# Gate rows on VectorE, weight conversion on ScalarE, and spread projections in the first attention's levels

**Trace summary.** One profiled execution on the slowest core, in us unless ns is written; L12 is line 12 of the kernel. 1 busy time (PEld: TensorE's weight loads), 2 busy tenths in 40 slices (PEclk: granted clock), 3 DMA queues, 4 the chain that ended last, 5 costly groups with the idle time before them and its releaser, 6 DMA issues.

```text
span 582.8 us, 10514 instructions
## 1 busy us (share of the span) xinstructions
PE 484.1 (83%) x4053; PEld 329.8 (57%) x4053; DVE 354.9 (61%) x808; ACT 254.3 (44%) x481; POOL 243.4 (42%) x164
## 2 busy tenths in 40 slices
PE   0769899799898999795945329999999999999992
PEld 0523466564444545443424316878787878788782
DVE  4997878955669979887999803342525161524320
ACT  1798533114474574570613405353526252535330
POOL 4101104241342242441644760566573839393822
PEclk9896999799899999897777559999999999999997
DMA  8000000434400000000703228082726455361322
GB/s 267 7 1 2 2 1 10 153 119 164 148 1 0 2 0 2 0 1 12 270 9 109 93 91 281 25 213 73 163 89 145 133 102 163 72 172 18 39 27 27
DMA packets 37382, 46.71 MB, mean 80 GB/s; under 512 B 3041, under 2 KB 33378, under 8 KB 37346
## 3 DMA queue, kind: packets, MB, share of 16 engines
q1 hardware_dynamic: 30050, 36.72, 19.9%
q0 software_dynamic: 7296, 9.51, 8.8%
HBM read 28.63 MB, written 17.58 MB: 79 GB/s over the span
## 4 chain that ended last, share of the span: by engine, by line
PE 62%; DVE 22%; ACT 6%; POOL 4%; issue 4%; DMA 1%; SPq 0%; DVEq 0%; POOLq 0%
PE psum L922 57%; POOL xdisp L533 3%; DVE arena L1574 2%; DVE arena L1579 2%; PE psum L1294 2%; PE psum L1121 1%; PE psum L950 1%; DVE XNB L383 1%; DMA X<-in_x 1%; DVE arena L1576 1%; DVE arena L1584 1%; DVE st L1347 1%; DVE X L1608 1%; DVE arena L1586 1%; DVE arena L1485 1%
## 5 line engine op out<-in xcount | busy, mean ns | idle before, releaser
L922 PE MATMUL psum<-arena 128*128 128x256 f16 (+6 forms) x2680 | 251.4, 261 | 5.8 <-DVE arena L1483 2.4
L922 PEld LDWEIGHTS psum<-arena 128*128 128x128 f16 (+5 forms) x2680 | 189.9, 104 | 55.0 <-issue 10.9
L1786 DVE SCALAR_TENSOR_TENSOR arena<-psum,arena 128x320 f16<-128x320 f32 x128 | 62.9, 492 | 141.0 <-ACT arena L900 140.7
L559 POOL TENSOR_TENSOR arena<-arena 128x2048 f16<-128x2048 f32 x14 | 63.0, 4518 | 78.1 <-DVE arena L1797 78.1
L900 ACT ACTIVATE arena<-psum 128x320 f16<-128x320 f32 x128 | 56.0, 437 | 40.9 <-PE psum L922 37.4
L568 POOL DMA_INDIRECT out<-arena x40 | 62.3, 1558 | 23.3 <-ACT arena L909 13.7
L909 ACT ACTIVATE arena<-psum,arena 128x256 f32<-128x256 f32 x40 | 19.0, 474 | 84.4 <-PE psum L922 84.4
L500 POOL TENSOR_TENSOR arena<-arena 128x512 f16<-128x512 f32 (+1 forms) x24 | 27.9, 1171 | 53.5 <-ACT arena L786 53.5
L533 POOL DMA_INDIRECT xdisp<-arena x32 | 34.8, 1089 | 21.9 <-DVE arena L1688 13.2
L922 PE MATMUL psum<-downQ,arena 128*128 128x256 f16 x192 | 29.1, 303 | 7.5 <-DVE X L1608 5.5
L922 PE MATMUL psum<-w1H 128*128 128x256 f16 x126 | 20.7, 325 | 17.2 <-POOL ones L532 17.2
(11 more groups left out here) (212 smaller groups left out, 838.7 us busy)
## 6 DMA issues: line engine op xcount, KB each, us to landing
arena<-in_w SPq DMA_DIRECT2D x16, 1024.0 KB, 5.3
xdisp<-ZR SPq DMA_DIRECT2D x40, 130.0 KB, 1.9
arena<-xdisp SPq DMA_DIRECT2D x7, 650.0 KB, 5.4
X<-in_x SPq DMA_DIRECT2D x4, 512.0 KB, 7.4
out<-X SPq DMA_DIRECT2D x4, 512.0 KB, 7.1
WST<-in_downT SPq DMA_DIRECT2D x1, 768.0 KB, 4.8
WST<-in_wqkv SPq DMA_DIRECT2D x1, 768.0 KB, 4.3
WST<-in_gateT SPq DMA_DIRECT2D x1, 704.0 KB, 5.9
```

Of the source, the lines that this page charges most:

```text
L559: g(nc.gpsimd.tensor_tensor(lo[:, par], stage, hi[:, par], ALU.subtract), done)
L922: return nc.tensor.matmul(o, l, r, start=start, stop=stop)
L1786: v(V.scalar_tensor_tensor(FL[:, f, us], PS[2 + 2 * (f % 2) + u][:, 0:CW], 0.0, FH[:, f, us], ALU.max, ALU.subtract), fl_ready)
```

**Timings so far.**

| | us |
|---|---|
| median of 3 | 589.32 (587.72 to 600.14) |
| profiled execution | 585.07 |
| its span | 582.8 |

**Reference program.**

```python
shift = silu(causal_depthwise_conv(x, conv_w, conv_b))
r, k = split(shift @ in_proj_w.T)                      # 64 wide each
ch = sigmoid(x @ ch_gate_w0.T @ ch_gate_w1.T + ch_gate_b1)
u = ch * x                                             # the "gate rows"
mg = shift @ mem_gate_w.T + mem_gate_b
sel, tau = softplus(mg[..., :M]), sigmoid(mg[..., M:])
g = -sel * tau
k = k / max(norm(k), eps) * sel ** tau
S = exp(g_t)[..., None] * S + k_t[..., None] * u_t[:, None, :]   # scan over 1024 steps
o_t = SCALE * einsum('bm,bmd->bd', r_t, S)
...
W = (wq.astype(float32) - 128.0) * scale[:, None]      # feed-forward, integer weights
```

**Change tried.** VectorE multiplies gate rows 0 to 3 between the first half's last levels; GpSimd keeps rows 4 to 7. ScalarE converts the three integer weights (Identity with a bias of -128), one before the second half's logarithm, two behind gates 4 to 7. GpSimd's split of the float weights waits for the second half's scores. The second half's key and query projections go into banks 6 and 7 and stand between other products; ScalarE's squares of the second half move behind the first half's scores; the dummy matmuls between products 5, 6 and 7 become one group behind product 7, and the wait on e_u_ready (the exponential of the second half) goes.

```diff
-        PROJ_BANK = ((6, 7, 2, 3), (6, 7, 2, 3))
-        SS_BANK = (0, 2)
+        PROJ_BANK = ((6, 7, 2, 3), (6, 7, 6, 7))
+        SS_BANK = (0, 6)
...
@@ GpSimd
-            gate_rows(range(4))
-            gate_rows(range(4, NT // 2))
-
-            for n, (dst, cols) in enumerate(((gateQ, C * HID), (upQ, C * HID), (downQ, HM * D))):
-                pool.wait_ge(stage_in, 16 * (n + 1))
-                g(nc.gpsimd.tensor_scalar(dst[:, :, :].rearrange("p c n -> p (c n)"), WST[:, 0:cols].bitcast(I32),
-                                          -128.0, 1.0, ALU.add, ALU.mult), stage_used)
+            gate_rows(range(NT // 4, NT // 2))
+            pool.wait_ge(a_ready, 2)
...
@@ ScalarE
-                        act.wait_ge(u_ready, m - 3)
+                        act.wait_ge(u0_ready, m - 3)
...
                     exp_u(1)
-                    squares(1)
...
+            def weights_16(n):
+
+                dst, cols = ((gateQ, C * HID), (upQ, C * HID), (downQ, HM * D))[n]
+                if n == 0:
+                    act.wait_ge(offset_ready, 1)
+                act.wait_ge(stage_in, 16 * (n + 1))
+                a(nc.scalar.activation(dst[:, :, :].rearrange("p c n -> p (c n)"), WST[:, 0:cols].bitcast(I32),
+                                       ACT.Identity, bias=offset[:, 0:1]), stage_used)
+
             projections(1)
-            log_ss(1)
             place_wide(0)
             keys_turned(0)
             place_rest(0)
+            squares(1)
+            log_ss(1)
+            weights_16(0)
             exp_log()
             log_q(1)
             key_scale(1)
             gates(range(4, 8))
+            weights_16(1)
+            weights_16(2)
             place_wide(1)
...
@@ TensorE
             level_products(0, 0)
             level_products(0, 1)
+            level_products(0, 2)
+            pe.wait_ge(scores_read, 2)
             project(1, range(2, 3))
+            level_products(0, 3)
             pe.wait_ge(ch_ready, 1)
             input_gate(2)
-            level_products(0, 2)
+            pe.wait_ge(proj_ready, 1)
+            level_products(0, 4)
             project(1, range(3, 4))
-            square_sums(1)
-            level_products(0, 3)
+            level_products(0, 5)
             pe.wait_ge(ch_ready, 2)
             input_gate(3)
+            pe.wait_ge(rwdiag_ready, 1)
+            level_products(0, 6)
+            square_sums(1)
+            pe.wait_ge(ch_ready, 4)
+            level_products(0, 7)
             pe.wait_ge(proj_ready, 2)
-            pe.wait_ge(ssm_ready, 2)
-            pe.wait_ge(rwdiag_ready, 1)
-            level_products(0, 4)
-            pe.wait_ge(ch_ready, 4)
-            pe.wait_ge(e_u_ready, 2)
-            for n in range(5, len(LEVELS) + 1):
-                level_products(0, n)
-                keep_clock(6, 4)
+            keep_clock(7, 4)
...
-                pe.wait_ge(u_ready, NT // 4 * (h + 1))
+                pe.wait_ge(u_ready if h else u0_ready, NT // 4)
+                if not h:
+                    pe.wait_ge(ssm_ready, 2)
...
@@ VectorE
+            def gate_row(m):
+                n, q = divmod(m, CH // 2)
+                t0 = a_tiles(n)[2 * q]
+                rows = XN[:, t0:t0 + 2, :].rearrange("p t d -> p (t d)")
+                dve.wait_ge(ch_ready, m + 1)
+                v(V.tensor_tensor(rows, rows, GATES[m], ALU.mult), u0_ready)
...
                     level(h, n)
-                    if h == 0 and n == 3:
-                        guard_norm(1)
+                    if h == 0 and n >= 3:
+                        gate_row(n - 3)
...
+                if h == 0:
+                    guard_norm(1)
```

More of the change, by code:

```diff
@@ L290, in build @@
         ZR = sb("ZR", [P, TOPK * D])
+        offset = sb("offset", [P, 1])
         psum = ctx.enter_context(nc.psum_tensor("psum", [P, 8, 512], F32))
@@ L350, in build @@
         w1_high, w2_high = sem("w1_high"), sem("w2_high")
+        u0_ready, scores_read, offset_ready = sem("u0_ready"), sem("scores_read"), sem("offset_ready")
         wide_placed, windows_ready, a_rest, last_row = sem("wide_placed"), sem("windows_ready"), sem("a_rest"), sem("last_row")
@@ L471, in _ @@
             g(nc.gpsimd.tensor_tensor(b1L[:, :], b1_s[:, :], b1H[:, :], ALU.subtract), gate_w16)
+            g(nc.gpsimd.memset(offset[:, :], -128.0), offset_ready)
             def gate_rows(ms):
@@ L688, in signs @@
                     act.wait_ge(proj_ps, 4 * h + 2)
-                    a(nc.scalar.activation(TAU[:, cs], PS[7][:, :], ACT.Sigmoid, bias=warmth))
+                    a(nc.scalar.activation(TAU[:, cs], PS[7][:, :], ACT.Sigmoid, bias=warmth), scores_read)
                 if h == 0:
@@ L1085, in _ @@
                     pe.wait_ge(kt_ready, h)
-                else:
-                    pe.wait_ge(e_u_ready, 2)
                 for j in range(CH):
```

**Outcome.** Run time went down by 1.5%.

| | us |
|---|---|
| changed kernel, median of 4 | 578.73 (575.70 to 579.77) |
| its profiled execution, and the span of it | 577.98, 575.8 |
| kernel before, measured beside it | 588.52 |
| ratio to the kernel before | 0.9848, 95% interval 0.9811 to 0.9885 |

The kernel is 1.5% faster: 0.0152 x 588.5 = 8.9 us, with an interval of 6.8 to 11.1 us. One of the four executions of the kernel before, 600.14 us, was a slow one and is left out of the ratio. The span of the profiled executions fell by 7.0 us (582.8 to 575.8). That is less than 8.9 because the profiled execution of the kernel before, 585.07 us, was quicker than all the others measured beside it; the traces can account for the 7.0 us only.

A forecast was written before the change was run, and what follows sets the result against it. The prediction took TensorE to bound the first half's levels and VectorE the second's: 589.3 - 3.0 - 2.3 = 584.0 us, range 579.5 to 588.5, with 0.93 for within 2%.

The forecast's parts named there:

- In the first half's levels TensorE sets the pace; dropping the wait ahead of product 5 is worth 2.0 us.: First half: TensorE's chain has one hole, 1.99 us, waiting for the second half's exponential; removing that wait gains 2.0 us.
- The 3.0 us of the forecast: First half's levels: end 3.0 us sooner, 2.0 us from the dropped wait and 1.0 us from fewer dummy matmuls.
- Two groups of dummy matmuls fewer: 1.0 us.: Between TensorE's products: two dummy groups become one behind the last; one spans 0.98 us, and 1.0 us is counted.
- Squares are ready just before VectorE asks: ScalarE: second-half squares, some 3.5 us plus one conversion, move behind the first half's attention and still finish in time.
- The gate rows cost VectorE 0.69 us each, but it has slack there.: First half: four rows on VectorE cost about 0.69 us each, absorbed because it waited for products and no longer meets GpSimd's rows.
- Conversions off GpSimd give back 2 x 1.15 = 2.3 us.: Second half, VectorE's chain: two operations stretched from 0.43 to 1.58 and 1.57 us by GpSimd's conversions recover 2.3 us.
- The clock falls, or ScalarE's longer queue delays the second half: Strongest opposing case: lower TensorE clock or late second-half softplus costs over 5 us, some 592 us; slower by over 2%: 0.03.

**Why the prediction was right on the course, small on the size, and wrong in its first step.**

The time was forecast at 584.0 us, a gain of 5.3 us, faster but within 2%. It measured 578.73 us, 0.8 us below the forecast's lower end of 579.5; the ratio of 0.9848 applied to the 589.32 us of the forecast gives 580.4, inside it. The gain is 8.9 us (6.8 to 11.1).

**Main cause.** Two parts of the change carry it. Moving the integer conversions from GpSimd to ScalarE is worth about 4 us: with them back on GpSimd the kernel took 582.68 us and not 578.73, and by the ratios to the kernel before (0.9929 and 0.9848, whose intervals do not touch) it is 4.8 us. TensorE's new order of products and projections in the first half, together with moving ScalarE's squares behind the placing of the scores, is worth about 4.5 us (2.8 to 6.1): these alone took the kernel before to a ratio of 0.9924 (0.9896 to 0.9952).

**"In the first half's levels TensorE sets the pace; dropping the wait ahead of product 5 is worth 2.0 us."** This step failed. With only that wait taken away the hole was gone and the ratio was 0.999 (0.9965 to 1.0016), 0.6 us; its first half was 40.71 us long, against 40.00 before. VectorE and ScalarE were nearly as late as TensorE. In the kernel before, VectorE ended its key scaling at 73.2 us, half a microsecond ahead of product 7's end (73.7). With the wait gone it needed the same 19.0 us from its first level operation to there. It had waited 1.42 us for product 2, 0.33 us for the square sums and 0.71 us for product 4, since two projections, those sums and two gate inputs stood ahead of them. ScalarE had 3.7 us of squares and logarithm between the exponential and the placing of the scores. Taking away the wait and moving the squares still gave no gain clear of the noise (0.9989, 0.9969 to 1.0009). Only with the products placed ahead of the projections did VectorE finish sooner: 15.7 us from its first level operation to the end of the key scaling in the changed kernel (54.31 to 69.99), 19.0 us before (54.19 to 73.20), and 16.1 and 17.7 us in the two kernels that had the new order with gate rows 0 to 3 on GpSimd. The 3.0 us of the forecast came near the 3.9 us of the trace, but by another road; that nearness is luck.

**"Two groups of dummy matmuls fewer: 1.0 us."** No run shows this term by itself. Its price came from a group that ran at half rate, 0.98 us; the changed kernel's group ahead of the key transposes takes 0.61 us.

**"Squares are ready just before VectorE asks": right, but only half of the matter.** The first squares were done at 76.0 us and VectorE read them from 77.88 on, without a wait. The forecast checked what the move might cost, and missed what it gives. With the squares put back ahead of the placing, the kernel took 581.85 us, 3.1 us more, and TensorE stood idle for 4.61 us. The order needs the squares' move: without it the first half was 40.78 us long. The squares' move without the order gained nothing that can be measured.

**"The gate rows cost VectorE 0.69 us each, but it has slack there."** The price was right. The slack, its waits for products, was no margin to spend, as its half microsecond at the end shows. The forecast also named what made the rows nearly free: four meetings with GpSimd, of about 1.0 us each, went at the same time. With rows 0 to 3 back on GpSimd the first half was 0.4 us longer, and the time 578.85 us, no measurable difference (ratio 0.9897, 0.9834 to 0.9959). With the conversions on GpSimd in both cases, the rows on VectorE gave 582.68 us (ratio 0.9929) and on GpSimd 582.39 us (0.9924). By its name this is the change's first item, and no run shows that it brings anything.

**"Conversions off GpSimd give back 2 x 1.15 = 2.3 us."** The mechanism was right and the term too small: 4.0 us measured. The stretched operations are there again when the conversions return (1.51 and 1.63 us, where such an operation otherwise takes 0.42). This agrees with the Trainium skill, "SBUF — State Buffer", section on SBUF's two separate sides: a GpSimd operation and a VectorE one with two SBUF inputs contend for one port pair, and the first to start holds it for the whole instruction. In the kernel before, a conversion ran from 104.14 to 105.64 us, and the VectorE operation that began at 104.33 ended at 105.91. What the forecast left out is TensorE's clock. The stretched VectorE operations made holes on TensorE (1.45 us ahead of product 5, 0.50 us ahead of the key transposes), and the granted clock was 0.50 from 109 to 119 us. The last 44 matmuls ahead of the second half's outputs took 7.79 us before, 8.32 us with the conversions put back, 6.09 us in the changed kernel: 1.7 to 2.2 us on top of the stretched operations. The clock showed two levels: 16 small matmuls took 0.96 us at a granted clock of 1.00 and 1.60 us at 0.50. That it knows two levels agrees with the Trainium skill, "TensorE: Matmul & The Clock Gate", part 1. Dummy matmuls in the hole did not win it back (0.9989, 0.9957 to 1.0021): TensorE then waited 1.76 us for VectorE ahead of the key transposes, and the half rate came behind that.

**"The clock falls, or ScalarE's longer queue delays the second half": did not come.** The granted clock rose, from 0.94 to 0.98 in the first half's levels and from 0.73 to 0.95 ahead of the second half's outputs, with eight dummy matmuls fewer. ScalarE's logarithm for the second half's softplus began at 82.95 us, released by VectorE and not held by its own queue, which had been free since 80.4. The time given for this case, 592 us, does not follow from its loss: 5 us on top of 584.0 make 589.

**What stays open.** TensorE's order was not tried without the dummies' removal and without the new place of VectorE's guard of the key norm, which also left this stretch (0.69 us). The changed kernel's second half measured 38.11 us in its own trace and 36.27 in the trace with the gate rows on GpSimd, where its code is the same; the difference comes with the stop of 2.02 us in product 5, whose cause is not shown. How often it comes in executions without a trace is not known, and it may be a part of each difference of 3 to 5 us between kernels told here. By the traces the conversions are worth 3.3 us (41.36 against 38.11) or, against the trace without the stop, 5.1 us. And the timed gains need not add up: 4.0 or 4.8 and 4.5 us make 8.5 or 9.3, beside 8.9.

**What to carry to other kernels.**

When three engines hand small pieces to one another, the engine with a visible hole is not the only one to blame: ask of each of the others when it would have been done had the hole not been there, and give a single wait the worth of the smallest of these margins. Here the wait alone, and the wait with ScalarE's squares, gained nothing that could be measured until the order of the products was changed too. And where TensorE waits for an engine that GpSimd slows, count the matmuls behind the wait at the lower clock as well: here that nearly doubled the worth of moving the conversions away.

**What the hardware showed that was not expected.**

TensorE stopped for 2.02 us inside one product, where the profile shows no semaphore wait. It came again with 1.56 us after the same 33 matmuls in the kernel with the squares put back, and did not come in the kernel with the gate rows on GpSimd (product 5 in one piece, 0.69 us). In the changed kernel an instruction packet was on its DMA queue shortly before (102 to 103 us; share of 16 engines):

```profile
q8 instruction: 1, 0.02, 6.1%
```

That does not show that the stop is a wait for instructions. The packet passed in the first quarter of that microsecond, the stop began at 102.57, and no further one came before it ended at 104.58. The trace without the stop has such packets too, one from 101 to 102 us and one from 104 to 105. The Trainium skill, "Runtime: NRT & Kernel Launch", section on instruction fetch mechanics, has fetches in blocks of 16 KiB that are mostly hidden; no run here tells whether this is one that is not.

Holes of about the same length did not always lower the clock. With the conversions put back, a hole of 1.45 us ahead of product 5 left the products behind it at full rate (product 7 in 0.96 us); one of 1.81 us ahead of the key transposes was followed by half rate (1.11 us for four transposes, 0.60 in the changed kernel's first half). In the kernel before, the same 1.45 us were followed by half rate 1.6 us later, from product 6 on (0.89 and not 0.60 us, product 7 in 1.60 us). And in the first half, with the same two holes of 0.73 and 0.45 us ahead of products 6 and 7, product 7 took 0.96 us in the kernel with only the wait taken away and 1.47 us in the one with the squares moved too.
